# The expert LayerNorm's bias moved from a matmul of its own into row 127 of DMA-made inputs, with new engine orders

**Trace summary.** How to read it: one execution, slowest core, us unless ns; L and a number is a source line. 1 busy time by engine, 2 the same in 40 slices (tenths; PEclk the granted TensorE clock), 3 DMA queues, 4 the chain that set the end, 5 groups by cost and what they waited for, 6 DMA issues and landing times.

```text
span 577.9 us, 19315 instructions
## 1 busy us (share of the span) xinstructions
PE 530.9 (92%) x5838; PEld 418.0 (72%) x5838; DVE 496.6 (86%) x2467; ACT 400.7 (69%) x814; POOL 289.5 (50%) x427
## 2 busy tenths in 40 slices
PE   5618999999999999999999999999999999999994
PEld 2605777778777777787878777787778777787773
DVE  5486999998898899898898889898898889898864
ACT  0236777677777777777778777777777787777761
POOL 2105454555555455555656455555656455555642
PEclk9967999999999999999999999999999999999999
DMA  3110222322112222221122222222122222221110
GB/s 97 44 36 12 45 49 56 57 47 57 33 40 45 54 54 54 45 54 42 36 48 46 54 54 54 45 54 45 36 46 46 54 54 54 45 54 39 31 34 19
DMA packets 88359, 27.12 MB, mean 47 GB/s; under 512 B 69495, under 2 KB 88333, under 8 KB 88334
## 3 DMA queue, kind: packets, MB, share of 16 engines
q1 hardware_dynamic: 88334, 26.81, 22.3%
HBM read 5.83 MB, written 4.19 MB: 17 GB/s over the span
## 4 chain that ended last, share of the span: by engine, by line
PE 51%; DVE 27%; issue 13%; DVEq 1%; POOL 1%; ACT 0%; POOLq 0%; ACTq 0%
PE ps_o L1319 13%; PE ps_z L1289 7%; DVE scrap L649 4%; PE ps_h L1212 4%; PE ps_s L1270 3%; PE ps_h L1213 3%; PE ps_h L1214 3%; PE ps_a L1248 3%; PE ps_o L1328 3%; DVE acc L768 2%; PE ps_h L1306 2%; DVE rope_qk L614 2%; PE ps_a L1256 2%; DVE acc L761 2%; PE ps_a L1249 2%
## 5 line engine op out<-in xcount | busy, mean ns | idle before, releaser
L1069 POOL TENSOR_SCALAR_AFFINE_SELECT probs<-probs 128x512 f32<-128x512 f32 x256 | 164.8, 649 | 159.4 <-ACT probs L983 156.6
L983 ACT ACTIVATE probs<-ps_s 128x768 f32<-128x768 f32 x256 | 193.5, 810 | 13.2 <-PE ps_s L1273 13.2
L1319 PE MATMUL ps_o<-w_sb,hid_t 128*128 128x128 f32 x1024 | 145.0, 285 | 0.0
L1319 PEld LDWEIGHTS ps_o<-w_sb,hid_t 128*128 128x128 f32 x1024 | 126.3, 191 | 18.0 <-issue 12.3
L990 ACT ACTIVATE hid_t<-ps_h 128x512 f32<-128x512 f32 x128 | 76.1, 595 | 58.5 <-PE ps_h L1306 55.1
L1289 PE MATMUL ps_z<-probs,vz 128*32 128x256 f32 (+1 forms) x2048 | 103.1, 330 | 0.1
L1289 PEld LDWEIGHTS ps_z<-probs,vz 128*32 128x32 f32 x2048 | 55.3, 109 | 42.3 <-POOL probs L1069 11.3
L1212 PE MATMUL ps_h<-xt_h,w_h 128*128 128x256 f32 x256 | 82.5, 322 | 0.1
L768 DVE SCALAR_TENSOR_TENSOR acc<-ps_o,scale_e,acc 128x128 f32<-128x128 f32 x192 | 58.1, 344 | 16.8 <-PE ps_o L1319 14.2
L1214 PE MATMUL ps_h<-xt_h,w_l 128*128 128x256 f32 x256 | 72.3, 283 | 0.0
L1213 PE MATMUL ps_h<-xt_l,w_h 128*128 128x256 f32 x256 | 71.8, 280 | 0.0
(11 more groups left out here) (169 smaller groups left out, 1070.0 us busy)
## 6 DMA issues: line engine op xcount, KB each, us to landing
x_in<-in_L_attn_x SPq DMA_DIRECT2D x32, 128.0 KB, 2.1
out<-y SPq DMA_DIRECT2D x32, 128.0 KB, 1.8
qk_t<-stack SPq DMA_TRANSPOSE x64, 3.2
w_raw<-in_L_ffn_w SPq DMA_DIRECT2D x1, 512.0 KB, 4.2
w_sb<-in_L_ffn_w SPq DMA_DIRECT2D x1, 512.0 KB, 3.8
b_raw<-in_L_ffn_ln_b SPq DMA_DIRECT2D x12, 1.0 KB
consts<-in_constants SPq DMA_DIRECT2D x1, 136.0 KB, 2.7
consts<-in_constants SPq DMA_DIRECT2D x1, 90.0 KB, 2.4
```

What stands on the lines that cost most here:

```text
L983: a.activation(probs[g % 2][:, heads, :], ps_s[:, heads, 0:3 * 128], ACT.Square, scale=1.0 / DH).then_inc(s_probs.sem, 1)
L1069: g_.affine_select(out=diagonal, in_=diagonal, compare_op=ALU.is_ge, fill=0.0, base=0, pattern=[[0, 2], [0, 2], [1, 128]], channel_multipl ...
L1319: last = t_.matmul(ps_o[:, t * D:(t + 1) * D], hid_t[e % 2][:, at:at + 128], w2_sb[:, e * CH + c, :], start=(c == 0), stop=(c == CH - 1))
```

**Timings so far.**

| what | value |
|---|---|
| median of three executions | 580.35 us |
| the profiled execution | 579.63 us |
| its span in the profile | 577.9 us |
| TensorE's (PE's) clock granted, mean | 0.983 of full speed |
| PE matmul busy | 530.9 us (92%) |
| ScalarE (ACT) busy | 400.7 us (69%) |
| GpSimd (POOL) busy | 289.5 us (50%) |
| chain that ended last | PE 51%, DVE 27%, issue 13% |
| PE's waits between 200 and 500 us | 9 waits for `std_cols`, 5.4 us in all, 0.6 us the longest |
| data moved by DMA | 27.12 MB; queue 1 uses 22.3% of its 16 engines' time |

**Reference program.**

```python
xn = layernorm(x)                                   # no gain, no bias
# attention, 16 heads of 8: q, k are RMS-normed and rotated
z = (square(q @ k.T / 8) * causal) @ v
attn = xn + z @ Wo.T
# mixture of 4 experts, the best 2 of which count
g = softmax(layernorm(xn, rn_g, rn_b) @ router_w.T); w, idx = top_k(g, 2); w /= sum(w) + 1e-8
hid = relu(layernorm(xn @ w1[e], ln_g[e], ln_b[e]))  # 128 -> 256
ffn = sum over the two e of w[e] * (hid @ w2[e])     # 256 -> 128
out = x + attn + layernorm(ffn, on_g, on_b)
```

**Modification.** The matmul of `b_rows` with `std_t` is gone from `hidden`. ln_b becomes row 127 of W1's scaled tile instead (that row of W1 is free: x is centred, so 127 features carry it). For each sequence, DMAs copy the two halves of the transposed input four times, once for each expert (512 KB for each half), and two small DMAs then write the std rows into row 127 of these copies. `hidden` reads the copies and waits for the small DMAs. The tile of std shrinks from 96 rows to 8. The halves `xt_h` and `xt_l` come free when they are copied and the Gram pass is done, not when the hidden layers are done. The orders of PE, VectorE, ScalarE and GpSimd are changed; on ScalarE the squares of scores 2 come ahead of relu 1 and `widen` after relu 3, on GpSimd the first two masks come ahead of `rope_sin` and `residual`. The diff, cut; signals and tiles that are only declared or dropped are left out:

```diff
@@ -147,7 +145,9 @@
         xt_l = [sb(f"xt_l{p}", [128, SEQ], F32R) for p in range(2)]
         vz = [sb(f"vz{p}", [128, NT, NG * 136]) for p in range(2)]
         qk_t = [sb(f"qk_t{p}", [128, 2 * NG, SEQ], F16) for p in range(2)]
-        std_t = [sb(f"std_t{p}", [128, SEQ], F32R) for p in range(2)]
+        std_t = [sb(f"std_t{p}", [2 * EXPERTS, SEQ], F32R) for p in range(2)]
+        xe_h = [sb(f"xe_h{p}", [128, EXPERTS, SEQ], F32R) for p in range(2)]
+        xe_l = [sb(f"xe_l{p}", [128, EXPERTS, SEQ], F32R) for p in range(2)]
         rq_t = [sb(f"rq_t{p}", [128, SEQ]) for p in range(2)]
         scale_e = [sb(f"scale_e{p}", [128, NT, EXPERTS]) for p in range(2)]
         stats = sb("stats", [128, 2 * NT, 6])
@@ -175,7 +175,7 @@
         root2 = sb("root2", [128, NR])
         F_AT, X_AT = NV + NT, NV + NT + 2 * NT
         std = sb("std", [128, NV])
-        std_cols = sb("std_cols", [128, NT, 96])
+        std_cols = sb("std_cols", [128, NT, 2 * EXPERTS])
         lg2 = sb("lg2", [128, NT, EXPERTS])
         lg_max = sb("lg_max", [128, NT])
...
-                for e in range(EXPERTS):
-                    r = 32 * quadrant + e
-                    load(loaded_b, b_raw[r:r + 1, e, :], ln_b[e:e + 1, :])
+            sp.wait_ge(w1_scaled.sem, 1)
+            load(loaded_b, w1_g[D - 1:D].rearrange("p e h -> p (e h)"), ln_b.rearrange("e h -> (e h)").unsqueeze(0))
             sp.wait_ge(on_b_zeroed.sem, 1)
             for r in (0, 32):
                 load(loaded_on_b, on_b_raw[r:r + 1, :], on_b.unsqueeze(0))
             load(loaded_out, w2_sb[:], w2.rearrange("e (c h) d -> h (e c) d", h=128))
             load(loaded_out, on_g_all[:], on_g.partition_broadcast(128))
 
+            def copy_x(n, p):
+                sp.wait_ge(s_xt_h.sem, s_xt_h.at(n, 1))
+                sp.nop(nofuse=True)
+                if s_hid.due(n - 2, NG):
+                    sp.wait_ge(s_hid.sem, s_hid.at(n - 2, NG))
+                    sp.nop(nofuse=True)
+                copies = [128, EXPERTS, SEQ]
+                sp.dma_start(xe_h[p][:].bitcast(F32), xt_h[p][:].bitcast(F32).unsqueeze(1).to_broadcast(copies)).then_inc(x_copied[p].sem, 16)
+                sp.wait_ge(s_xt_l.sem, s_xt_l.at(n, 1))
+                sp.nop(nofuse=True)
+                sp.dma_start(xe_l[p][:].bitcast(F32), xt_l[p][:].bitcast(F32).unsqueeze(1).to_broadcast(copies)).then_inc(x_copied[p].sem, 16)
+
+            def place_std(j, p):
+                sp.wait_ge(x_copied[p].sem, x_copied[p].at(j - p, 32))
+                sp.nop(nofuse=True)
+                sp.wait_ge(s_std_t.sem, s_std_t.at(j, 1))
+                sp.nop(nofuse=True)
+                for k, xe in enumerate((xe_h, xe_l)):
+                    sp.dma_start(xe[p][D - 1:D, :, :].bitcast(F32),
+                                 std_t[p][k * EXPERTS:(k + 1) * EXPERTS, :].bitcast(F32)).then_inc(std_placed[p].sem, 16)
+
             def turn_stacks(n, p):
                 sp.wait_ge(s_stack.sem, s_stack.at(n, 2))
+                sp.nop(nofuse=True)
                 if s_scores.due(n - 2, NG):
                     sp.wait_ge(s_scores.sem, s_scores.at(n - 2, NG))
-                sp.nop(nofuse=True)
+                    sp.nop(nofuse=True)
                 for t in range(NT):
                     sp.dma_start(qk_t[p][:, :, t * 128:(t + 1) * 128],
                                  stack[:, t].rearrange("p k h s d -> p (k h s d)"),
@@ -380,14 +398,20 @@
 
             def batch(j, p):
                 n, q = j + 1, 1 - p
+                if exists(j):
+                    place_std(j, p)
+                if exists(n):
+                    copy_x(n, q)
                 if exists(n) and exists(n + 2):
                     if s_base0.due(n, 1):
                         sp.wait_ge(s_base0.sem, s_base0.at(n, 1))
+                        sp.nop(nofuse=True)
                     sp.dma_start(x_in[q][:], x_v[:, bass.ds((n + 2) * NT, NT), :]).then_inc(x_loaded[q].sem, 16)
                 if exists(n):
                     turn_stacks(n, q)
                 if exists(j - 1):
                     sp.wait_ge(s_y.sem, s_y.at(j - 1, 1))
+                    sp.nop(nofuse=True)
                     sp.dma_start(out_v[:, bass.ds((j - 1) * NT, NT), :], y[q][:]).then_inc(y_stored[q].sem, 16)
 
...
@@ -495,8 +518,8 @@
             def setup_gram():
                 dve.wait_ge(ln_g_ps.sem, 1)
                 dve.wait_ge(w1_centred.sem, 1)
-                v.tensor_tensor(w1_g[:].rearrange("p (b e) h -> p b (e h)", b=2),
-                                w1_c[:].rearrange("p (b e) h -> p b (e h)", b=2), ps_s[:, 2:4, :],
+                v.tensor_tensor(w1_g[0:D - 1].rearrange("p (b e) h -> p b (e h)", b=2),
+                                w1_c[0:D - 1].rearrange("p (b e) h -> p b (e h)", b=2), ps_s[0:D - 1, 2:4, :],
                                 ALU.mult).then_inc(w1_scaled.sem, 1)
                 dve.wait_ge(gram_high.sem, 1)
...
@@ -540,6 +559,8 @@
                     dve.wait_ge(s_root2_r.sem, s_root2_r.at(m, 1))
                 else:
                     dve.wait_ge(s_root2.sem, s_root2.at(m, k))
+                if k == 2 and exists(m - 2) and s_scale_e.due(m - 2, NT):
+                    dve.wait_ge(s_scale_e.sem, s_scale_e.at(m - 2, NT))
                 newton(k, s_root2, root2_in[:], root2_r[:], root2_a[:], root2_b[:], root2[:])
 
...
@@ -579,8 +600,10 @@
 
             def xt_low(n, p):
                 dve.wait_ge(s_xt_h.sem, s_xt_h.at(n, 1))
-                if s_hid.due(n - 2, NG):
-                    dve.wait_ge(s_hid.sem, s_hid.at(n - 2, NG))
+                if x_copied[p].due(n - 2 - p, 32):
+                    dve.wait_ge(x_copied[p].sem, x_copied[p].at(n - 2 - p, 32))
+                if s_gram.due(n - 2, NT):
+                    dve.wait_ge(s_gram.sem, s_gram.at(n - 2, NT))
                 v.tensor_tensor(xt_l[p][0:D - 1, :], ps_h[0:D - 1, 0:SEQ], xt_h[p][0:D - 1, :].bitcast(F32),
                                 ALU.subtract).then_inc(s_xt_l.sem, 1)
 
@@ -677,9 +700,8 @@
                     v.tensor_copy(std_high.bitcast(F32R), std3).then_inc(s_std_cols.sem, 1)
                 else:
                     dve.wait_ge(s_std_cols.sem, s_std_cols.at(n, 1))
-                    v.tensor_tensor(std_cols[:, :, 32:32 + EXPERTS], std3, std_high,
+                    v.tensor_tensor(std_cols[:, :, EXPERTS:2 * EXPERTS], std3, std_high,
                                     ALU.subtract).then_inc(s_std_cols.sem, 1)
-                    v.tensor_copy(std_cols[:, :, 64:64 + EXPERTS], std_high).then_inc(s_std_cols.sem, 1)
 
             both, square = [128, NT, EXPERTS], [128, NT, EXPERTS, EXPERTS]
...
@@ -807,88 +829,86 @@
                 if has_j:
                     router_logits(j, 2)
                     std_columns(j, 1)
-                if has_m:
-                    input_stats(m, p)
-                if has_j:
-                    gate_total(j)
-                if has_n:
-                    xt_low(n, q)
-                if has_j:
                     router_rank(j, 1)
                 if has_h:
                     scale_z(h, q)
-                if has_j:
-                    router_rank(j, 2)
-                    router_rank(j, 3)
-                if has_h:
                     combine(h, q, 2, 0)
                     combine(h, q, 2, 1)
+                if has_m:
+                    input_stats(m, p)
+                if has_n:
+                    xt_low(n, q)
+                if has_j:
+                    router_rank(j, 2)
+                if has_n:
+                    x_twice_low(n, q)
+                if has_j:
+                    gate_total(j)
+                    router_rank(j, 3)
+                if has_n:
+                    router_var(n, q, 1)
+                if has_j:
+                    router_weights(j, p, 0)
+                    router_weights(j, p, 1)
                 if has_n:
                     rope_cos(n, 0)
                     rope_cos(n, 1)
-                if has_j:
-                    router_weights(j, p, 0)
-                    router_weights(j, p, 1)
-                if has_n:
-                    x_twice_low(n, q)
-                if has_j:
-                    router_weights(j, p, 2)
-                if known(j) and j == -1:
-                    setup_gram()
-                if has_n:
-                    variances(n, q, 0)
                 if has_h:
                     combine(h, q, 3, 0)
                     combine(h, q, 3, 1)
+                if has_j:
+                    router_weights(j, p, 2)
+                if has_h:
                     add_attention(h, q)
-                if has_n:
+                if has_m:
+                    input_moments(m, p)
+                if has_j:
+                    router_weights(j, p, 3)
+                if known(j) and j == -1:
+                    setup_gram()
+                if has_n:
+                    variances(n, q, 0)
                     rope_sum(n)
-                if has_j:
```

(146 more changed lines are left out.)

13 lines of the change are left out of this document (removed).

**Effect.** The edit hardly moved the run time (-0.27%).

The changed kernel takes 578.11 us (median of ten runs), the kernel before 579.22 us beside it. The ratio is 0.9973, with a 95% interval of 0.996 to 0.9985: faster by a quarter of a per cent, where 24 us had been forecast. The profiled execution has a span of 576.4 us.

A forecast was written before the change was run, and what follows sets the result against it. TensorE (PE) was taken as the bound. Eight std matmuls at 0.11 us, 0.9 us a step, made 29 us over 32 steps; some four fifths, 24 us, were counted on, giving 556 us, 546 to 573 at 8 in 10.

The forecast's parts named there:

- 24 us had been forecast: Whole kernel: a gain of 24 us, some four fifths of 29 us, ending at 556 us.
- The price of a std pass: On PE: 0.11 us between starts for each std matmul; eight make 0.9 us a step, 29 us over 32 steps.
- the copies are not waited for: DMA: two 512 KB copies a step, landing in about 4.2 us each, needed a step later, cost nothing.
- the std rows come in time: DMA within the step: about 5 us hold ScalarE's copy, queue and landing, about 3 us together; just fits.
- The loss of 35 us: Std rows queue behind the step's output store, landing 2 us late: some 35 us lost, 615 us; slower had chance 0.11.
- the second bound: VectorE: busy 496.6 us, 15.5 us a step with its ends, against PE at about 15.1 us plus its wait.
- some four fifths of the 29 us: Whole kernel: the share of PE's saving expected to remain with VectorE as second bound, 24 us.
- matmul behind matmul: PE's step: apart from one 0.59 us wait for VectorE's std columns, PE never stands still.
- The step of 16.65 us: PE: one step, from 292.81 to 309.46, taken as the length of all 32.
- 533 of 577.9 us: Whole kernel: the 16.65 us step spread over 32 steps, as a part of the kernel's time.

**Why the prediction was wrong.**

**The main cause.** The change took 0.94 us of matmuls out of each step of PE (eight std passes at 0.11 to 0.12 us), as forecast, and its new order of VectorE's work put one tiny instruction, the multiply and add of two columns that makes `gate_den`, under GpSimd's 1.29 us product with the sines. It took 1.08 us there instead of 0.15. It stands ahead of the variances on VectorE, and PE's second Gram product waited 0.81 us a step for these, 26 of the 30 us gained in 32 steps. An estimate from the lengths of the steps gives the rest: longer gaps between PE's matmuls took some 0.4 us a step, and a wait of 0.3 us a step for the std columns went. With that instruction and the tiny ones that use its result moved behind `mean_squares`, the kernel took 553.53 us against 582.6 us of the kernel before on the same chip (0.9497); with VectorE untouched and the product with the sines cut to one of 32 heads, 549.93 against 579.77 us (0.9487). Both ways end at the same place from either side of the collision, so the meeting of the two instructions is shown, not argued. Not shown is how the 29 us of the kernel with the instruction moved divide between the passes and the orders: no run had four passes and the new orders without the meeting.

**What was right.** The price of a std pass, 0.11 us in a row of matmuls, and eight of them a step. In the kernel with GpSimd's masks and its product with the sines cut small (535.32 us), PE ran without idle time at 14.93 us a step; the kernel before, in the quicker of its alternating steps, took 15.82 us. Right too that the copies are not waited for, that they land in 3.4 and 4.1 us (4.2 was assumed), and that the std rows come in time: in the steady part PE's weight loads waited for them 0.2 us at most, in every second step. The loss of 35 us that was named as the other side did not come about.

**The step that failed.** "With PE down to about 15.1 us plus its wait, VectorE becomes the second bound. I count on some four fifths of the 29 us." The second bound was named rightly and sized wrongly. VectorE's busy time, 15.5 us a step with the ends, was taken from the kernel before as if it were a property of its instructions; in the changed kernel it was 16.3. For the diff also reordered VectorE and GpSimd, and an instruction's duration depended on what GpSimd did at that moment: the four that grew most, `gate_den`, the rotation's sum, the copy of k and the normed input, grew by 2.1 us a step together, others shrank, and VectorE was busy 96.25 us in 100 instead of 90.66. The orders were not walked through at all; the term for them in the sum was zero. Alone, with four passes kept, they made the kernel slower (586.79 against 582.6 us, 1.0074), and three of the four were as long there as in the changed kernel; the normed input, 0.5 of the 2.1 us, was not.

**A second step that failed.** "The rest is matmul behind matmul", so that all PE time saved would be time saved. With the orders of before and the std passes gone the kernel was no faster (582.86 against 582.6 us, 1.0009): PE's waits grew by 0.96 us a step, to 0.93 us for the std columns and 0.35 for an expert's sum, while VectorE waited for the transposed input and the Gram product. In the profile before PE had looked like the bound, with 0.6 us of waiting in every second step, yet VectorE's chain was as long as PE's. That it binds in the old order is read from that run's waits; no run took it away there. So a gain needed new orders too, and that the kernel with `gate_den` moved gained 29 us, near the 24 forecast, does not bear out a sum that had the orders at nothing.

**A misreading.** The step of 16.65 us that the prediction took for all was one of two that alternate; the other took 15.82 us, and the mean was 16.27. "533 of 577.9 us" was 31 steps of 16.27, 504 us, and the ends.

**What the small gain is.** The steps take 16.27 us before and 16.29 after. By the profiles the 1.1 us of the medians lies ahead of the steady part, in the setup and the filling of the pipeline: VectorE's first product that makes z_t, one for each sequence, comes 2.4 us earlier. What there gives it was not tried.

**What to carry to other kernels.**

When a diff reorders engines, an old profile's durations hold only for instructions whose neighbours on other engines stay. Before counting on the busy time of VectorE, lay its new order beside GpSimd's and look for VectorE instructions with two inputs in SBUF under a long GpSimd instruction; a busy share that rises while the count of instructions falls is the sign of it afterwards. An instruction of two columns can cost 5% of a kernel if a wait that does not show as a wait is put at the head of another engine's chain.

**What the runs showed of the hardware.**

A VectorE instruction that has to wait for GpSimd shows as busy, not as idle: `gate_den`, 2 elements in each partition, was busy 1.08 us and ended within 0.01 us of GpSimd's instruction. With the GpSimd instruction cut small it took 0.15 us at the same place. Instructions with one input in PSUM ran through beside the same product: two that make `acc`, the weighted sum of the experts, took their usual 0.3 us each as it began, and in the kernel with `gate_den` moved the attention's sum took its usual 0.41 us wholly under it.

On this the Trainium skill, on the page "SBUF — State Buffer", section "Who interferes with whom", says that a VectorE instruction with two SBUF inputs contends with a GpSimd instruction that reads SBUF, and that one with at most one SBUF input outside the 2-port modes does not contend. The same page of the Trainium skill, section "SBUF: two separate sides", says that whichever of the two starts first keeps the ports for its whole instruction and fully blocks the other. The trace agrees: `gate_den`, which started 0.22 us behind the product, took 1.08 us and ended with it, and `acc` was not lengthened.

Two instructions with one input each grew under GpSimd's masks, the copy within `stack` (563 against 261 ns with the masks cut small) and `xn` (758 against 342 ns). They fit what the Trainium skill says on the page "SBUF — State Buffer", section "Who interferes with whom", that copies and `tensor_scalar` can enter 2-port modes and then contend. Which mode they ran in no run here shows.

DMA copies of 1 MB a step within SBUF raised the traffic from 47 to 114 GB/s and did not lengthen `gate_den` and `rope_qk`, the rotation's sum: with the copies and the old orders they took 155 and 697 ns, against 152 and 694 without copies. The router's product, `lg`, took 429 ns there against 303, but started while GpSimd ran its masks; with the same copies in the changed kernel it took 218.
